# A graph network's edge phases: loops written out, gathers indexed from the resident table, sums in two buffers

**Profiler page.** One profiled execution on the slowest core, in us unless ns is written; L12 is line 12 of the kernel. 1 busy time (PEld: TensorE's weight loads), 2 busy tenths in 40 slices (PEclk: granted clock), 3 DMA queues, 4 the chain that ended last, 5 costly groups with the idle time before them and its releaser, 6 DMA issues. The chain is left out here.

```text
span 3651.7 us, 73093 instructions
## 1 busy us (share of the span) xinstructions
PE 2818.9 (77%) x20270; PEld 1869.5 (51%) x20270; DVE 1436.9 (39%) x4326; ACT 1246.6 (34%) x6520; POOL 1667.5 (46%) x1749
## 2 busy tenths in 40 slices
PE   8877777777777877777698878888878888788884
PEld 6644455454454555545475545544545455445442
DVE  4433333333333433334353443443444334434444
ACT  4332333323333333233242333333333333333332
POOL 3354544444444554445333444444554444444441
PEclk9977867777787777777756787777887777777876
DMA  5322222222222222222251222222222222222225
GB/s 161 93 70 59 70 64 68 64 64 63 66 68 65 76 69 68 65 62 71 74 177 56 64 61 62 61 61 61 65 63 62 61 62 61 61 61 61 63 62 155
DMA packets 226728, 264.39 MB, mean 72 GB/s; under 512 B 69464, under 2 KB 186944, under 8 KB 226566
## 3 DMA queue, kind: packets, MB, share of 16 engines
q0 software_dynamic: 85280, 156.13, 15.7%
q1 hardware_dynamic: 134854, 103.78, 9.9%
q10 hardware_dynamic: 6560, 4.10, 0.4%
HBM read 215.71 MB, written 48.09 MB: 72 GB/s over the span
## 5 line engine op out<-in xcount | busy, mean ns | idle before, releaser
L946 POOL DMA_INDIRECT G<-table,idx x1662 | 1594.4, 959 | 1720.9 <-DVE idx L1200 1218.8
L821 PE MATMUL aps<-Pr,S 128*32 128x160 f32 (+1 forms) x13296 | 1084.7, 405 | 272.8 <-issue 267.8
L821 PEld LDWEIGHTS aps<-Pr,S 128*32 128x32 f32 x13296 | 550.1, 128 | 690.5 <-issue 605.8
L1092 ACT ACTIVATE agg_sb<-aps 128x64 f32<-128x64 f32 x554 | 123.7, 223 | 1758.0 <-remote 1043.4
L810 DVE TENSOR_TENSOR Pr<-wps,G 128x384 f32<-128x384 f32 x554 | 307.2, 555 | 987.9 <-PE wps L799 412.5
L1188 DVE TENSOR_TENSOR S<-eq,meta_sb 128x384 f32<-128x384 f32 x554 | 307.9, 556 | 879.2 <-remote 727.1
L808 DVE TENSOR_TENSOR Pr<-wps,G 128x288 f32<-128x288 f32 x1385 | 549.9, 446 | 0.0
L1007 PE MATMUL tps<-ident,agg_sb 128*96 128x128 f32 (+1 forms) x554 | 197.7, 357 | 407.1 <-issue 272.7
L801 PE MATMUL wps<-tp_sb,query 64*128 64x224 f32 x1662 | 468.5, 424 | 2.8 <-issue 2.8
L799 PE MATMUL wps<-fc_sb,hid 100*128 100x192 f32 x1662 | 433.8, 410 | 10.4 <-issue 10.4
L1007 PEld LDWEIGHTS tps<-ident,agg_sb 128*96 128x96 f32 (+1 forms) x554 | 79.7, 144 | 624.6 <-issue 567.4
(11 more groups left out here) (121 smaller groups left out, 1719.2 us busy)
## 6 DMA issues: line engine op xcount, KB each, us to landing
query<-query_t SPq DMA_DIRECT2D x139, 192.0 KB
G<-table,idx POOLq DMA_INDIRECT x1662
rad<-split_d SPq DMA_DIRECT2D x417, 54.0 KB
acc<-zero POOLq DMA_DIRECT2D x40, 400.0 KB, 3.6
acc<-sums SPq DMA_DIRECT2D x554, 20.0 KB
table<-rows SPq DMA_DIRECT2D x20, 400.0 KB, 2.8
accin<-acc SPq DMA_DIRECT2D x20, 400.0 KB, 4.0
accout<-acc SPq DMA_DIRECT2D x20, 400.0 KB, 5.6
```

The lines of the kernel that those rows point to most:

```text
L821: return nc.tensor.matmul(out_ap, s_ap, p_ap[:, cols], start=start, stop=stop, tile_position=tile)
L946: pool.indirect_dma_start(out=G[:, j, c, :], out_offset=None, in_=table[n][:, :], in_offset=bass.IndirectOffsetOnAxis(ap=idx[:, j, c:c + 1 ...
```

**Timings so far.**

| quantity | value |
|---|---|
| time, median of 3 runs | 2458.65 us (2452.19 to 2459.64) |
| span of the profiled execution | 3651.7 us |
| instructions in the profile | 73,093 |
| TensorE busy, matmuls | 2818.9 us (77%) |
| GpSimd busy | 1667.5 us (46%) |
| VectorE busy | 1436.9 us (39%) |
| ScalarE busy | 1246.6 us (34%) |
| mean granted TensorE clock | 0.775 of full speed |
| DMA, mean rate | 72 GB/s |

**Task.**

```python
h = jnp.maximum(_layernorm(x, axis=-1), 0.0)
h0, h1 = _fctp_scalar_attr(h0_in, h1_in, z, W_l1_0, W_l1_1)       # per node
w = silu(edge_features @ W_fc1 / sqrt(12)) @ W_fc2 / sqrt(100)     # per edge, 192 wide
e0, e1 = h0[edge_src], h1[edge_src]                                # gather, 160 wide
m0a = w0 * e0 * y0
m0b = w3 * einsum('eui,ei->eu', e1, y1) / sqrt(3.0)
m1a = (w1 * e0)[:, :, None] * y1[:, None, :]
m1b = w2[:, :, None] * (e1 * y0[:, :, None])
ns = segment_sum(concat([m0a, m0b]), edge_dst) * inv               # per node
nv = segment_sum(concat([m1a, m1b]), edge_dst) * inv
x = x + c_s * skip(h) + c_x * linear(ns, nv)
```

**Patch.** Each engine's loop over the quads is replaced by 70 copies of its body with constants. The gathers take their indices straight from `src_sb` and wait for the products that freed the buffer G, so that the copies into `idx` and their semaphore fall away. `sums` gets a second buffer: ScalarE writes the buffer of the quad's parity and waits for the stores of two quads before.

```diff
+def unrolled(count, body):
+    for i in range(count):
+        body(i)
...
-        idx = sb("idx", [P, QUAD, CHUNKS], I32)
+        idx = sb("idx", [P, 1], I32)
...
-        sums = sb("sums", [P, F])
+        sums = sb("sums", [P, 2, F])
...
-                        sp.dma_start(to, sums[j * WIN:(j + 1) * WIN, :]).then_inc(sum_out[j], 16)
+                        sp.dma_start(to, sums[j * WIN:(j + 1) * WIN, i % 2, :]).then_inc(sum_out[j], 16)
...
-                        quad(0)
-                        quad(1)
-                        with sp.Fori(2, NQUAD - 3) as i:
-                            quad(i)
-                        quad(NQUAD - 3)
-                        quad(NQUAD - 2)
-                        quad(NQUAD - 1)
+                        unrolled(NQUAD, quad)
...
-                        waits_alone(pool, idx_done, g + 1, 1)
+                        wait_for(pool, P_done, g + 1 - QUAD)
                         for c in range(CHUNKS):
+                            m = g * CHUNKS + c
                             pool.indirect_dma_start(out=G[:, j, c, :], out_offset=None, in_=table[n][:, :],
-                                                    in_offset=bass.IndirectOffsetOnAxis(ap=idx[:, j, c:c + 1], axis=0)).then_inc(gathered[j], 16)
+                                                    in_offset=bass.IndirectOffsetOnAxis(ap=src_sb[:, m:m + 1], axis=0)).then_inc(gathered[j], 16)
...
-                        rolled(pool, NQUAD, quad)
+                        unrolled(NQUAD, quad)
...
-                        rolled(pe, NQUAD, quad, tail=2)
+                        unrolled(NQUAD, quad)
...
-                            wait_for(act, sum_out[j], 16 * i)
-                        act.activation(sums[:, :], sums_ps(), ACT.Copy).then_inc(sum_done, 1)
+                            wait_for(act, sum_out[j], 16 * (i - 1))
+                        act.activation(sums[:, i % 2, :], sums_ps(), ACT.Copy).then_inc(sum_done, 1)
...
-                        rolled(act, NQUAD, quad, tail=2)
+                        unrolled(NQUAD, quad)
...
-                    def indices(g, j):
-
-                        dve.tensor_copy(idx[:, j, :], src_sb[:, bass.ds(g * CHUNKS, CHUNKS)]).then_inc(idx_done, 1)
...
-                            if within(g + QUAD, 0, NSUP):
-                                indices(g + QUAD, j)
...
-                        for j in range(QUAD):
-                            indices(j, j)
...
-                        rolled(dve, NQUAD, quad, tail=2)
+                        unrolled(NQUAD, quad)
```

More of the change, by code:

```diff
@@ L767, in edge_phase @@
             n = L.n
-            idx_done = sem(f"idx_done{n}")
             edge_in = [sem(f"edge_in{n}{h}") for h in range(2)]
@@ L900, in chunk @@
                         e0 = bass.ds(m * P, P)
-                        sp.dma_start(idx[:, 0, 0:1], src_t[:, bass.ds(m, 1)]).then_inc(c_in, 16)
+                        sp.dma_start(idx[:, 0:1], src_t[:, bass.ds(m, 1)]).then_inc(c_in, 16)
                         sp.dma_start(g_dst[:, :], dst_t[:, bass.ds(m, 1)]).then_inc(c_in, 16)
@@ L956, in chunk @@
                         pool.indirect_dma_start(out=G[:, 0, 0, :], out_offset=None, in_=table[n][:, :],
-                                                in_offset=bass.IndirectOffsetOnAxis(ap=idx[:, 0, 0:1], axis=0)).then_inc(c_gathered, 16)
+                                                in_offset=bass.IndirectOffsetOnAxis(ap=idx[:, 0:1], axis=0)).then_inc(c_gathered, 16)
                         waits_alone(pool, c_ready, m + 1, 1)
@@ L960, in chunk @@
                         pool.indirect_dma_start(out=acc[n][0], out_offset=bass.IndirectOffsetOnAxis(ap=g_to[:, 0:1], axis=0),
-                                                in_=sums[:, :], in_offset=None, compute_op=ALU.add).then_inc(c_added, 16)
+                                                in_=sums[:, 0, :], in_offset=None, compute_op=ALU.add).then_inc(c_added, 16)
                     with pool.If(is_windowed(pool)):
-                        rolled(pool, NQUAD, quad)
+                        unrolled(NQUAD, quad)
                     with pool.Else():
@@ L1154, in chunk @@
                         act.wait_ge(c_sum_ps, m + 1)
-                        act.activation(sums[:, :], sums_ps(), ACT.Copy).then_inc(c_sum, 1)
+                        act.activation(sums[:, 0, :], sums_ps(), ACT.Copy).then_inc(c_sum, 1)
                     with act.If(is_windowed(act)):
```

**Outcome.** Run time went up by 0.85%.

The changed kernel takes 2476.01 us (median of 4 runs, 2470.32 to 2482.33) against 2458.23 us before (median of 4, one more than above): a ratio of 1.0085, 95% interval 1.0068 to 1.0101. It is slower by about 18 us, 0.85%. The forecast was 2430 us, faster; the measured time lies inside the forecast's range, 2330 to 2490 us, but on the other side of the starting time.

What follows compares the result with a forecast made beforehand. The prediction took GpSimd's gathers to bound the kernel: 1662 x 1.25 = 2078 us plus the phases outside, about 2450 us. From the measured 2458.65 us it took 28 us of slack, giving about 2430 us, range 2330 to 2490.

Steps and rivals of the forecast that it cites:

- GpSimd sets the pace: GpSimd's gathers, one per 1.25 us (0.95 work, 0.30 between), already bound the timed kernel: 1662 take 2078 us.
- What stands outside the gathers: Time outside the gathers: 148.8 us before the first, 172 us between the layers, about 50 us at the end.
- The copies and the second buffer of the sums: Removing VectorE's 554 index copies and ScalarE's store waits (150.7 us in 45 places) was expected mostly hidden behind the gathers.
- The slack of the loops: Around the gathers, straight code was to win 0.2 us in each of 139 quads, about 28 us.
- The other side: Straight code brought in per quad: an engine waiting 0.5 us in each of 139 gives about 2525 us; slower had chance 0.22.

Runs made afterwards that it cites:

- run 67: No run's label: in the words "run 67 times in each layer" it counts how often TensorE's loop of a quad is executed.

**Why the prediction was wrong.**

**The main cause.** The change made the kernel 18 us slower because TensorE's loop was written out. Its code then comes in during the run, in 165 packets of 16 KB instead of 13. The rows of a gather that such a packet meets mostly land late, VectorE falls out of step with the gathers, and its multiplication S more often is running when a gather begins; that gather waits for it. Gathers set the time, so what they lose is lost in full: they took 2107 us in the changed kernel and 2084 us with TensorE, VectorE, ScalarE and SyncE looped. These 23 us are of the profiled executions; between the medians of the runs it is 18. With TensorE's loop alone put back the changed kernel took 2455.94 us against 2455.85 us before (ratio 1.0002, 0.9993 to 1.0012). With those four engines looped and the gathers written out the kernel took 2457.1 us, and with TensorE then written out too 2484.49 us. With S left out and all the code packets kept the changed kernel took 2452.83 us.

**GpSimd sets the pace: right.** The prediction read 0.95 us of work and 0.30 us between two gathers from the trace, 2078 us for 1662, and took the kernel to be bound by them. In the changed kernel, whose profile is undisturbed, all gaps between the gathers of a layer are 0.30 to 0.32 us. With S left out the gathers took 2078 us to the microsecond. For the kernel before, whose profile is stretched, it follows from the time: with the gathers written out and the index copies taken out, and the other four engines looped as before, the gathers have no gap and the kernel took 2457.1 us, against 2456.06 us before.

**What stands outside the gathers: right in the sum, by luck.** It was put at 148.8 us before the first gather, 172 us between the layers and about 50 us at the end, 371 us in all. The changed kernel has 148.7, 163.3 and 61.7 us there, 373.7 in all. The 172 us were read from the stretched trace. The end was counted from TensorE's last matmul at 3608 us, which leaves 43 us of that trace and not 50, and what lies between the last gather and that matmul was left out. The two errors cancel. Nor did the sum, 2450 us, meet the measured 2458.65 us nearly to the microsecond: it left 9 us open.

**The copies and the second buffer of the sums: right.** They were taken to lie mostly off the path. With the index copies put back the changed kernel took 2475.34 us, and with the copies taken out of the looped kernel it took 2457.1 us against 2456.06 us. ScalarE's 150.7 us of waits for the stores were an effect of the stretched profile: with one buffer, four engines looped and an undisturbed profile they are 7.7 us.

**The slack of the loops, 28 us: wrong, and the step that failed.** The prediction allowed 0.2 us of lost time around the gathers in each quad, to be won by straight code. It was no reading of the trace, and it led to 2430 us, 20 us less than the prediction's own sum of bare gathers and phases outside. With four engines looped the gathers run without a gap and take 2084 us, 6 us over the bare 2078, and the phases outside are no shorter in sum. There was almost nothing to win, so everything hung on what the change might add, and that was put at nothing in the sum.

**The other side: right in the root, wrong in the way.** The strongest way to a slower kernel was that an engine waits 0.5 us per quad for its code, 2525 us. Code that has to be brought in is the cause, but the engine on the path, GpSimd, never waits for its own, and TensorE shows no gap of 0.1 us inside its groups of sums, weights or output matmuls. The loss is 23 us over 140 quads, 0.16 us in each, by three steps: a packet of TensorE's code, a late VectorE, a held gather.

The first step can be read from the semaphore events with which a gather's rows report their landing (some events are missing from the trace, so a landing is the last one recorded). In 105 of the 554 supers (three gathers each) of the changed kernel a 16 KB packet ran within the 2 us after the third gather began. There the last landing came 3.59 us after that beginning in the median, in the other 449 supers 2.60 us; it was later than 3.2 us in 71 of the 105 and in 41 of the 449. With TensorE's loop put back alone 15 of 554 were that late, and with S left out and the packets kept 114: the late landings come with the packets, not with the held gathers. How a packet delays a landing inside the DMA engines was not shown.

The later steps are read directly. In one place of layer 0 TensorE, waiting for the late products, idles 1.73 us, its matmuls soon afterwards run at 1.2 GHz (a granted clock of 0.51 over 6.5 us), and S ends up on a gather's beginning, which makes that gather 0.41 us longer. Over layer 0 the granted clock was 0.94, against 0.99 with four engines looped and 0.97 with TensorE's loop put back alone. In 239 supers of the changed kernel the products began more than 2.2 us after the end of the third gather; what came last before them was the landing in 119, TensorE's weights in 95 and VectorE's own work in 25. Behind such late products stand 121 of the 156 gathers that began during S, with 22.7 of the 26.8 us by which those 156 were held: 11.3 us where the landing came last, 9.1 us where the weights did and 2.4 us where VectorE's own work did. How much of the 9.1 us is the lower clock and how much an earlier packet is open.

The Trainium skill, page "Runtime: NRT & Kernel Launch", section "Instruction fetch mechanics", says that a long program is streamed in blocks of 16 KiB by a DMA queue of the sequencer's own and that crossing a block is mostly hidden. The traces agree on the blocks of TensorE (165 packets of 16 KB); the packets that brought in the other engines' code were of 8 KB. The cost here is not the engine's own crossing: it came out at another engine, 23 us.

The Trainium skill, page "SBUF — State Buffer", section "SBUF: two separate sides", says that VectorE and GpSimd share a pair of SBUF ports as an exclusive lock: a VectorE operation with two inputs in SBUF meets there a GpSimd operation that reads SBUF, and whichever starts first keeps the pair while the other waits. The traces agree on who waits: S has two inputs in SBUF and a gather takes its indices from SBUF; a gather that begins with 0.4 to 0.5 us of S to go takes 0.32 us longer, and of 454 during which S began all but one took their 0.95 us. Pr, with one input in PSUM, held 0.3 us in 584 meetings. That the ports are the reason no run here shows.

**What to carry to other kernels.**

Where one engine issues without a gap, the time can only fall if that engine's count, the length of its instructions or what stands outside them falls; add up its pitch, the time from one start to the next, over all of them first (1662 x 1.25 us), and ask of a change what it does to that pitch. A forecast under that sum needs a term that is measured, not a guess. TensorE's code, written out, was loaded while the kernel ran, so write out only an engine that gains by it: here TensorE's loop cost nothing and its 2.7 MB of straight code cost 18 us. Engines that run in lockstep can be kept off each other by chance; a change that disturbs their phase costs time in a place that the diff does not touch, so look for the instructions whose mean has grown (949 to 963 ns here) and sort them by what the neighbour did when they began.

**What the runs showed of the hardware.**

- An indirect gather of 128 rows takes 0.95 us on GpSimd and, in these traces, starts every 1.25 us for over 1000 us on end, with one exception: if VectorE is in an operation with two inputs in SBUF, a gather that begins then is held. In the changed kernel S (0.55 us) held gathers by up to 0.41 us; the short comparison (0.25 us) and the splits of layer 0 held 2 us in all. Multiplications that read PSUM (Pr, 0.45 and 0.56 us) hold it hardly at all, 0.3 us in 584 meetings, and a short copy with one input in SBUF (the indices, with the copies put back) held none of 16.
- A packet of 16 KB of TensorE's code, running within the 2 us after a super's third gather began, went with a landing at 3.6 us instead of 2.6 us after that beginning (medians of 105 and 449 supers). With TensorE looped and the 8 KB packets kept 15 of 554 landings were later than 3.2 us.
- TensorE's loop of a quad, run 67 times in each layer, needed hardly any code from memory: with TensorE's loop put back q8 moved 13 packets in the whole run, one between 173 and 1196 us and none between 1386 and 2387 us.
- The profiled execution of the kernel before spanned 3651.7 us and was the only one far from its timed runs; with the index copies taken out, GpSimd's gathers written out and the other loops kept the span was 2457.1 us. What stretched it was not tried.
